# Row-tiled score products, kept dense weights, and normalisations moved between engines

**Trace summary.** How to read it: one execution, slowest core, us unless ns; L and a number is a source line. 1 busy time by engine, 2 the same in 40 slices (tenths; PEclk the granted TensorE clock), 3 DMA queues, 4 the chain that set the end, 5 groups by cost and what they waited for, 6 DMA issues and landing times.

```text
span 1794.5 us, 37887 instructions
## 1 busy us (share of the span) xinstructions
PE 1647.9 (92%) x11508; PEld 1350.7 (75%) x11508; DVE 1332.8 (74%) x2928; ACT 1115.0 (62%) x1955; POOL 604.5 (34%) x867
## 2 busy tenths in 40 slices
PE   5999999999999999948999999999998888989998
PEld 3666666666666666637988888898988888878987
DVE  7788889999999899846565655556566666677787
ACT  5887777777777777824555555555555655535453
POOL 4235544555555555423000000000002122687554
PEclk9999999999999999968999999999999999999999
DMA  5233433333333333426435444444435555799985
GB/s 194 89 111 120 130 117 123 124 128 124 121 112 129 118 121 119 139 76 215 165 129 169 138 160 150 142 154 138 164 118 189 181 181 179 241 312 302 305 284 179
DMA packets 213813, 286.53 MB, mean 160 GB/s; under 512 B 14204, under 2 KB 161660, under 8 KB 213756
## 3 DMA queue, kind: packets, MB, share of 16 engines
q1 hardware_dynamic: 193548, 244.38, 41.1%
q0 software_dynamic: 12288, 33.57, 5.5%
q10 hardware_dynamic: 7920, 7.87, 1.3%
HBM read 194.80 MB, written 90.96 MB: 159 GB/s over the span
## 4 chain that ended last, share of the span: by engine, by line
PE 43%; POOL 4%; issue 4%; DMA 2%; ACT 1%; DVE 1%; SPq 0%; DVEq 0%; ACTq 0%; POOLq 0%
PE y L1325 15%; PE gate L1305 13%; PE up L1305 13%; POOL picked L1233 3%; PE tp_e L1288 2%; ACT w_hi L1374 1%; POOL picked L1257 1%; DMA slot_rows<-stages,idx_s 1%; POOL slot_rows L261 0%; DVE h_full L1493 0%; DMA picked<-slot_rows,idx 0%; ACT h_hi L1398 0%; DMA stages<-xn_rows 0%; DVE res L1471 0%; DVE h_lo L1497 0%
## 5 line engine op out<-in xcount | busy, mean ns | idle before, releaser
L568 DVE TENSOR_REDUCE negm<-s_ps 128x2 f32<-128x512 f32 x512 | 327.9, 681 | 27.8 <-PE s_ps L804 27.4
L739 ACT ACTIVATE prob<-st_ps 128x512 f32<-128x512 f32 x512 | 283.6, 618 | 16.0 <-PE st_ps L814 14.4
L1219 POOL TENSOR_TENSOR w_lo<-w_raw,w_hi 128x1024 fp32r<-128x1024 f32 x15 | 35.6, 2373 | 654.5 <-ACT w_hi L1374 654.5
L804 PE MATMUL s_ps<-k_rows,q_rows 128*128 128x512 f32 x512 | 211.9, 468 | 42.9 <-DVE negm L568 33.4
L1325 PE MATMUL y<-w_hi,h_hi 128*128 128x256 f32 x824 | 240.1, 291 | 8.4 <-DVE h_lo L1497 8.4
L1398 ACT CAST h_hi<-h_full 128x512 fp32r<-128x512 f32 (+1 forms) x236 | 133.2, 564 | 178.4 <-DVE h_full L1493 178.3
L1325 PE MATMUL y<-w_lo,h_hi 128*128 128x256 f32 x824 | 239.6, 291 | 0.0
L1325 PE MATMUL y<-w_hi,h_lo 128*128 128x256 f32 x824 | 239.3, 290 | 0.0
L751 ACT CAST k_rows<-tp 64x512 fp32r<-64x512 f32 x256 | 149.1, 582 | 142.7 <-PE tp L793 139.5
L1497 DVE TENSOR_TENSOR h_lo<-h_full,h_hi 128x512 fp32r<-128x512 f32 (+1 forms) x236 | 177.6, 752 | 65.4 <-ACT h_hi L1398 65.4
L1392 ACT ACTIVATE act_g<-gate 128x512 f32<-128x512 f32 (+1 forms) x236 | 128.4, 544 | 155.8 <-PE up L1305 154.6
(11 more groups left out here) (195 smaller groups left out, 3611.4 us busy)
## 6 DMA issues: line engine op xcount, KB each, us to landing
w_raw<-in_L_ffn_ew SPq DMA_DIRECT2D x129, 512.0 KB, 4.4
w_raw<-in_L_ffn_sw SPq DMA_DIRECT2D x48, 512.0 KB, 6.1
slot_rows<-zeros SPq DMA_DIRECT2D x43, 512.0 KB, 3.1
c_in<-in_ctx SPq DMA_DIRECT2D x32, 512.0 KB, 3.4
rows<-slot_rows SPq DMA_DIRECT2D x28, 512.0 KB, 3.9
slot_rows<-y_out SPq DMA_DIRECT2D x28, 512.0 KB, 3.0
x_in<-in_x SPq DMA_DIRECT2D x32, 256.0 KB, 2.7
x_res<-in_x SPq DMA_DIRECT2D x32, 256.0 KB, 2.9
```

Of the source, the lines that this page charges most:

```text
L568: v.tensor_reduce(negm[:, j, mine], s_ps[:, a * HALF:(a + 1) * HALF].rearrange("p (h s) -> p h s", h=2), AX.X, ALU.max, negate=True).then_ ...
L739: a.activation(prob[:, s % 4, cols], st_ps[:, cols], ACT.Exp).then_inc(exp_done, 1)
L804: t.matmul(s_ps[:, a * HALF:(a + 1) * HALF], q_rows[:, pair, j * P:j * P + P], k_rows[p][:, 2 * pair:2 * pair + 2, :].rearrange("p a s -> ...
```

**Timings so far.**

- median of 3 runs: 1793.93 us (1793.04 to 1794.94)
- the profiled execution: 1796.32 us, span 1794.5 us
- TensorE clock granted, mean: 0.972
- TensorE busy: 1647.9 us (92%)
- VectorE busy: 1332.8 us (74%)
- ScalarE busy: 1115.0 us (62%)
- GpSimd busy: 604.5 us (34%)

**Computes.**

```python
def reference(x, ctx_2048, itok, b, sw1, sw2, sw3, ew1, ew2, ew3, rw, rb):
    # x (32, 256, 256), ctx (32, 256, 512), itok (32, 1); 16 heads of 16; 8 experts, top 2; hidden 512
    def xattn(memory, query, b, seq_len):
        k_mem, v_mem = jnp.split(memory, 2, axis=2)
        Q = split_heads(query, 16) * 16 ** (-0.5)
        logits = jnp.einsum('bhqd,bhkd->bhqk', Q, split_heads(k_mem, 16)) + b
        valid = (jnp.arange(S)[None, :] < seq_len[:, 0:1]).astype(jnp.float32)
        logits = logits + -1e12 * (1.0 - valid)[:, None, None, :]
        weights = jax.nn.softmax(logits, axis=-1)
        return merge_heads(jnp.einsum('bhqk,bhkd->bhqd', weights, split_heads(v_mem, 16)))

    def ffn(x):
        shared = (silu(x @ sw1) * (x @ sw2)) @ sw3
        probs = jax.nn.softmax(x @ rw + rb, axis=-1)
        w, idx = jax.lax.top_k(probs, 2)
        w = w / jnp.sum(w, axis=-1, keepdims=True)
        gates = sum(w[..., None] * one_hot(idx, 8), axis=-2)
        h = silu(x @ ew1[e]) * (x @ ew2[e])            # for each expert e
        return shared + sum_e(gates[..., e] * (h @ ew3[e]))

    x = x + xattn(ctx, layernorm(x), b, itok)
    return x + ffn(layernorm(x))
```

**Change tried.**

- `k_rows` has no zeros any more: both heads of a pair lie in the two halves of the partitions. A score product now takes the 64 rows of its head; products of the two halves follow each other in turn, and each half writes its own PSUM bank. The two 64x512 copies of `k_rows` become one of 128x512.
- The first normalisation (`x_in`) and the second (`xn`) go from VectorE to ScalarE, as activations with a scale and a bias; VectorE makes the biases (`shift1`, `shift2`).
- The residual sum `x2` goes from VectorE to GpSimd.
- In the expert phase the last shared tiles (from tile `KEPT` on) don't load and split their weights again, but use those in the two buffers.

```diff
--- before.py
+++ after.py
@@ -297,7 +297,7 @@
...
         k_tok = two("k_tok", [P, J, H, ROWS], F32R)
-        k_rows = two("k_rows", [P, H, S], F32R)
+        k_rows = two("k_rows", [P, PAIRS, S], F32R)
         q_rows = sb("q_rows", [P, PAIRS, S], F32R)
...
@@ -318,6 +318,8 @@
...
         rq = sb("rq", [P, J])
+        shift1 = sb("shift1", [P, J])
+        shift2 = sb("shift2", [P, J])
         beats = sb("beats", [P, J, E, E])
...
@@ -345,7 +347,6 @@
...
             sem, "const_ready key_ready zero_ready masks_zero bias_ready".split())
-        k_around = two_sems(sem, "k_around")
         k_zero, k_ones, q_zero, v_zero, v_ones = map(sem, "k_zero k_ones q_zero v_zero v_ones".split())
...
@@ -359,6 +360,7 @@
...
             sem, "s_done max_done m_hi_ready m_ready st_done exp_done pv_done".split())
+        shift1_ready, shift2_ready = sem("shift1_ready"), sem("shift2_ready")
         ve2_ready, rec_ready, att_done, x2_done, xn_done, logit_done, logit_ready = map(
...
@@ -367,10 +369,7 @@
...
 
-        k_own = [[t[hh * ROWS:(hh + 1) * ROWS].rearrange("p (a t) s -> p a t s", t=2)[:, :, hh, :] for hh in range(2)]
-                 for t in k_rows]
-        k_other = [[t[(1 - hh) * ROWS:(2 - hh) * ROWS].rearrange("p (a t) s -> p a t s", t=2)[:, :, hh, :] for hh in range(2)]
-                   for t in k_rows]
+        half = [slice(hh * ROWS, (hh + 1) * ROWS) for hh in range(2)]
         c_k = [t[:, :, 0:sh.D].rearrange("p j (h e) -> p j h e", e=DH) for t in c_in]
...
@@ -483,6 +482,11 @@
...
                 if prev:
+                    hold(pool, passed_pool, att_done, J * b)
+                    hold(pool, passed_pool, res_ld, 16 * b)
+                    hold(pool, passed_pool, x2_st, 16 * (b - 1))
+                    hold(pool, passed_pool, xn_done, J * (b - 1))
+                    g.tensor_tensor(x2[:], att[:].rearrange("p j h e -> p j (h e)"), x_res[:], ALU.add).then_inc(x2_done, 1)
                     hold(pool, passed_pool, ln2_stats, J * b)
...
@@ -563,7 +567,7 @@
...
                 for a in range(2):
-                    mine = slice(R * g + 2 * a, R * g + 2 * a + 2)
+                    mine = slice(R * g + a, R * g + R, 2)
                     dve.wait_ge(s_done, 2 * (U * b + u) + a + 1)
...
@@ -614,6 +618,7 @@
...
                         v.reciprocal(rec[:, j, :], o_heads[j][:, :, DH]).then_inc(rec_ready, 1)
+                    wait_for(dve, x2_done, b - 1)
                     for j in range(J):
...
@@ -622,16 +627,12 @@
...
 
-                if prev:
-                    dve.wait_ge(att_done, J * b)
-                    dve.wait_ge(res_ld, 16 * b)
-                    wait_for(dve, x2_st, 16 * (b - 1))
-                    v.tensor_tensor(x2[:], att[:].rearrange("p j h e -> p j (h e)"), x_res[:], ALU.add).then_inc(x2_done, 1)
                 place(3)
...
                     dve.wait_ge(rstd1_ready, b + 3)
+                    hold(dve, passed_dve, qf_ready, J * (b + 2))
                     v.tensor_scalar(rq[:], rstd1[:], q_scale[:, bass.ds(b + 2, 1)], None, ALU.mult).then_inc(rq_ready, 1)
...
@@ -639,9 +640,7 @@
...
                     dve.wait_ge(rq_ready, b + 3)
-                    for j in range(J):
-                        v.tensor_scalar(x_in[p][:, j, :], x_in[p][:, j, :], mv1[:, j, 0:1], rq[:, j:j + 1],
-                                        ALU.subtract, ALU.mult).then_inc(qf_ready, 1)
+                    v.scalar_tensor_tensor(shift1[:], mv1[:, :, 0], -1.0, rq[:], ALU.mult, ALU.mult).then_inc(shift1_ready, 1)
 
...
@@ -653,10 +652,7 @@
...
                     dve.wait_ge(rstd2_ready, b)
-                    wait_for(dve, xn_st, 16 * (b - 1))
-                    for j in range(J):
-                        v.tensor_scalar(xn[:, j, :], x2[:, j, :], mv2[:, j, 0:1], rstd2[:, j:j + 1],
-                                        ALU.subtract, ALU.mult).then_inc(xn_done, 1)
+                    v.scalar_tensor_tensor(shift2[:], mv2[:, :, 0], -1.0, rstd2[:], ALU.mult, ALU.mult).then_inc(shift2_ready, 1)
                 place(5)
...
@@ -712,8 +708,6 @@
...
                 v.memset(q_tok[1][:].bitcast(F32), 0.0).then_inc(q_zero, 1)
-                for hh in range(2):
-                    v.memset(k_other[1][hh].bitcast(F32), 0.0).then_inc(k_around[1], 1)
 
...
@@ -747,9 +741,7 @@
...
                         act.wait_ge(k_turned, QB * (b + 1) + n + 1)
-                        for hh in range(2):
-                            a.copy(k_own[1 - p][hh][:, 2 * n:2 * n + 2, :],
-                                   tp[hh * ROWS:(hh + 1) * ROWS, 0, :].rearrange("p (a s) -> p a s", s=S)).then_inc(k_rows_ready, 1)
+                        a.copy(pairs(k_rows[1 - p], n), tp[:, 0, :]).then_inc(k_rows_ready, 1)
                     if s % 2 == 1 and nxt:
...
@@ -760,6 +752,17 @@
...
                         a.copy(pairs(qm_rows, n), tp[:, 1, :]).then_inc(qm_rows_ready, 1)
+                    if s == 4 and nxt2:
+                        act.wait_ge(shift1_ready, b + 3)
+                        for j in range(J):
+                            a.activation(x_in[p][:, j, :], x_in[p][:, j, :], ACT.Identity, bias=shift1[:, j:j + 1],
+                                         scale=rq[:, j:j + 1]).then_inc(qf_ready, 1)
+                    if s == 5 and prev:
+                        act.wait_ge(shift2_ready, b)
+                        wait_for(act, xn_st, 16 * (b - 1))
+                        for j in range(J):
+                            a.activation(xn[:, j, :], x2[:, j, :], ACT.Identity, bias=shift2[:, j:j + 1],
+                                         scale=rstd2[:, j:j + 1]).then_inc(xn_done, 1)
                     if s == 0 and prev:
...
@@ -771,15 +774,11 @@
...
             act.wait_ge(zero_ready, 1)
-            for hh in range(2):
-                for k in range(0, PAIRS, ZT):
-                    a.copy(k_other[0][hh][:, k:k + ZT, :],
-                           zeros[(1 - hh) * ROWS:(2 - hh) * ROWS, :].rearrange("p (a s) -> p a s", s=S)).then_inc(k_around[0], 1)
             for p in range(2):
...
                     a.copy(v_cols[p][:].rearrange("p j h c -> p (j h c)")[:, cols], zeros[:]).then_inc(v_zero, 1)
-            pipeline(act, iteration, -1)
+            pipeline(act, iteration, -2)
 
...
@@ -796,24 +795,30 @@
...
                 g, j = u // J, u % J
-                pe.wait_ge(k_rows_ready, 2 * QB * b + 2 * g + 2)
+                pe.wait_ge(k_rows_ready, QB * b + g + 1)
                 pe.wait_ge(q_rows_ready, QB * b + g + 1)
...
                     pair = 2 * g + a
-                    wait_for(pe, max_done, 2 * (U * b + u) - 1 + a)
-                    t.matmul(s_ps[:, a * HALF:(a + 1) * HALF], q_rows[:, pair, j * P:j * P + P],
-                                    k_rows[p][:, 2 * pair:2 * pair + 2, :].rearrange("p a s -> p (a s)"),
-                                    start=True, stop=True).then_inc(s_done, 1)
+                    for hh in range(2):
+                        if a == 0:
+                            wait_for(pe, max_done, 2 * (U * b + u) - 1 + hh)
+                        c0 = hh * HALF + a * S
+                        last = t.matmul(s_ps[:, c0:c0 + S], q_rows[half[hh], pair, j * P:j * P + P],
+                                        k_rows[p][half[hh], pair, :], start=True, stop=True)
+                        if a == 1:
+                            last.then_inc(s_done, 1)
 
...
                 pe.wait_ge(qm_rows_ready, QB * b + u // 2 + 1)
-                for hh in range(2):
-                    wait_for(pe, exp_done, 2 * (U * b + u) - 1 + hh)
-                    for kt in range(J):
+                for kt in range(J):
+                    for hh in range(2):
+                        if kt == 0:
+                            wait_for(pe, exp_done, 2 * (U * b + u) - 1 + hh)
                         c0 = (hh * J + kt) * S
-                        last = t.matmul(st_ps[:, c0:c0 + S], k_rows[p][:, 2 * u + hh, kt * P:kt * P + P],
-                                        qm_rows[:, u, :], start=True, stop=True)
-                    last.then_inc(st_done, 1)
+                        last = t.matmul(st_ps[:, c0:c0 + S], k_rows[p][half[hh], u, kt * P:kt * P + P],
+                                        qm_rows[half[hh], u, :], start=True, stop=True)
+                        if kt == J - 1:
+                            last.then_inc(st_done, 1)
 
...
@@ -832,7 +837,7 @@
...
                 q = 1 - p
-                k_is, q_is, m_is = 2 * QB * (b + 1), QB * (b + 1), QB * b
+                k_is, q_is, m_is = QB * (b + 1), QB * (b + 1), QB * b
 
...
@@ -852,10 +857,6 @@
...
 
-                if cur and not prev:
-                    pe.wait_ge(k_around[1], 2)
-
-
                 def turns0():
...
@@ -865,7 +866,7 @@
...
                         pe.wait_ge(q_tok_ready, 4 * (b + 2))
-                        pe.wait_ge(k_rows_ready, k_is + 2)
+                        pe.wait_ge(k_rows_ready, k_is + 1)
                         turn(q_tok[q], 0, 0, q_turned)
...
```

(83 more changed lines are left out.)

**Effect.** The kernel now needs 4.6% more time.

The changed kernel takes 1876.85 us (median of 4 runs, 1870.67 to 1884.97) against 1793.72 us before. The ratio is 1.0455, with a 95% interval of 1.0434 to 1.0476: slower by 4.5%, where 1745 us was forecast, with a range up to 1782.

A forecast was written before the change was run, and what follows sets the result against it. The prediction took VectorE to bound the attention stretch and TensorE the shared tiles. Its sum was 1794 - 39 (attention) - 7 (kept weights) - 2 (setup) = 1746 us; it predicted 1745 us, range 1695 to 1782.

The forecast's parts named there:

- VectorE sets the pace, and the change takes 1.55 us a batch off it, 1.25 after collisions with GpSimd: Attention stretch: sum and normalisations leaving VectorE save 1.9 us a batch, shifts add 0.35, a collision 0.3; about 39 us altogether.
- Two terms: VectorE's chain in attention: the residual sum taken off saves 0.68 us; a new collision with GpSimd's sum gives back 0.3 us.
- ScalarE loses copies and gains four activations, which is about even: Attention stretch, ScalarE: losing half of its k_rows copies and gaining four activations should be about even.
- Products in the two halves run at the same time, which takes some 3 us a batch off TensorE: Attention score matmuls: overlapping halves save as much as half of each 464 ns, some 3 us a batch.
- TensorE gets shorter, so VectorE stays the bound and the time falls: Attention stretch: TensorE, the next limit, shortens by some 3 us a batch, so VectorE's 1.25 us a batch counts.
- The sum on GpSimd takes 1.3 us, early enough: Attention stretch: GpSimd's residual sum should take 1.3 us, like its other 128x512 operation, early enough for the statistics behind it.
- Kept weights give 7 us: Shared tiles, TensorE-bound: without loads and splits only idle time such as 9 of 100 us can shrink; 7 us taken.
- The setup gets 2 us shorter: Setup: it loses the key padding, estimated at 2 us.
- The strongest way to the other side: Attention: without overlap, 16 more score matmuls cost TensorE up to 3 us a batch; about 1815 us; chance of slower 0.09.

**Why the prediction was wrong.**

**The main cause.** The second normalisation (`xn`) was moved into ScalarE's program, and TensorE waits for it. Of all that the change does, taking back this alone brings the kernel from 1876.85 to 1795.91 us, the time of before: 81 us. ScalarE makes `xn` behind an exponential and two copies of the same step. TensorE's next instruction, in order, is the transpose of `xn`, so it stops 1.39 us in every batch. With 31 batches that is 43 us. The next scores come late, and VectorE's maxima wait for them: its idle time before them rose from 5.7 to 66.3 us in 350 us. The granted clock makes the larger part of what follows. Its mean over the attention phase was 0.82 in the changed kernel and 0.91 with `xn` taken back; in the low stretches it is at 0.50 (526 to 536 us, behind one of the stops), where 1.00 and 0.50 stand for the levels of 2.4 and 1.2 GHz. Between these two kernels TensorE has the same 6198 matmuls from the first to the last exponential. It is busy 745.6 us for them against 694.6, and idle 87.9 us against 57.5, so of 81 us some 51 are slower matmuls and 30 are idle time. That the clock carries a good part of the loss was also shown by adding matmuls to the changed kernel: at a clock of 1.00 it took 1837.12 us, 40 us less, although it did more. (There the stop for `xn` was shorter too, 0.65 us, so not all of the 40 us need be the clock.)

**Step by step.**

- *VectorE sets the pace, and the change takes 1.55 us a batch off it, 1.25 after collisions with GpSimd.* The sum came out right. From the first to the last exponential VectorE was busy 652.0 us before and 608.9 after, 1.4 us a batch. But it stopped setting the pace, so they were worth nothing. Two terms were mis-sized and made up for each other in part. The residual sum was read from one instance at 0.68 us; its mean was 0.96, and yet moving it took only 0.3 us a batch off VectorE (649.9 us with row tiling alone, 639.5 with the sum on GpSimd and the normalisations on VectorE), because other operations of VectorE got longer beside it. With the first normalisation on ScalarE too it was 631.3 us, another 0.3 us a batch less, and with `xn` there as well 608.9 us, 0.7 us a batch less.
- *ScalarE loses copies and gains four activations, which is about even.* This is the step that failed. As a sum of busy time it was near enough: 577.6 us in the attention phase before, 564.5 after. But ScalarE was judged by its load, not by where in its program the result that TensorE wants next would stand. On VectorE, with `xn` alone taken back, its two operations take 0.73 us and are done at 521.05 us, just before TensorE comes at 521.20; on ScalarE they take 1.11 us and come behind two copies, which hold them back from 522.82 to 523.76 us. TensorE waits 18.1 us for them in 350 us, against 0.5 us. The Trainium skill, "Trainium Architecture — The Big Picture", in its section "The five engines, in one table", says that VectorE is up to about 3 times faster at simple arithmetic for each element; the trace has the same direction and a ratio of 1.5 for a pair of these 128x256 operations.
- *Products in the two halves run at the same time, which takes some 3 us a batch off TensorE.* Right in kind: four 64-row products of 256 columns take 0.50 us, where two 128-row products of 512 took 0.73. The Trainium skill, "TensorE: Matmul & The Clock Gate", in "Part 3: Packing small matmuls — row/col tiling", says that small matmuls given different tiles of the array run in it concurrently; the trace agrees. The size was too large for the products it was read from: 0.23 us for each of 8 pairs is 1.8 us a batch at full clock.
- *TensorE gets shorter, so VectorE stays the bound and the time falls.* Here the forecast left the clock out. With the row tiling as the only change the granted clock from 45 to 400 us fell from 0.99 to 0.89, and the kernel took 1802.04 us, 0.3% more than before. TensorE was busy 687.8 us in its attention phase, against 690.8 before, and a value product took 448 ns on average instead of 401: it gave most of the shorter products back in slower ones.
- *The order of the products* was not in the forecast at all. A maximum's bank used to be filled while VectorE read the other; now it is complete only after both are free. With keys padded as before and both normalisations on ScalarE, the new order, width and banks took 1908.80 us against 1883.93 with the old: 25 us. What they cost in a kernel with row tiling wasn't measured.
- *The sum on GpSimd takes 1.3 us, early enough.* Right: it took 1.26 us, and with it on GpSimd and both normalisations on VectorE the kernel took 1793.12 us, so its place there cost nothing that shows in the time.
- *Kept weights give 7 us.* From the last exponential to the end the two profiled kernels that loaded every tile's weights took 1018.1 and 1022.9 us, and the six that kept them 1013.5 to 1016.9. That is 1 to 9 us less: the forecast lies in it, but the scatter is as large as the term.
- *The setup gets 2 us shorter.* Right: the first exponential started at 33.1 us instead of 35.1.
- *The strongest way to the other side* was that the halves don't overlap, at 1815 us. They do overlap; the loss came by another way and was four times as large (83 us against 21).

**What stays open.** With `xn` on VectorE the changed kernel still has the sum and the first normalisation off VectorE, row tiling and the kept weights, and gains nothing (ratio 1.0000, 0.9985 to 1.0014). VectorE is busy 20.8 us less than before from the first to the last exponential, but idle 31.5 us more: in 350 us it waits 23.5 us for scores before its maxima against 5.7, TensorE waits 25.4 us for VectorE as well, and the clock is 0.92. The order of the products and the lower clock may both bear on this; their shares weren't measured. A version with the old order of waits and row tiling wasn't tried. Nor was `xn` on ScalarE ahead of the two copies: that the place in the program, and not the longer operations, makes TensorE wait is read from the timeline. And without row tiling the same moves cost as much (1883.93 us) at a clock of 0.94, so there more of the loss is waiting; why the two kernels come out alike isn't known.

**What to carry to other kernels.**

Before moving an operation to an engine with time to spare, look up who takes its result next and what stands ahead of it in the new engine's program. A result that another engine waits for in order must be ready when that engine comes to it. Here 1.4 us of lateness in a batch cost 2.6 us a batch, while the moves with slack (the residual sum to GpSimd, the first normalisation to ScalarE) left the kernel at 1796 us, the time of before. Less work on TensorE is no gain by itself when another engine sets the pace: with shorter products as the only change the granted clock fell from 0.99 to 0.89, and the time was no better (1802.04 us). And moving an operation to GpSimd doesn't free its whole time on VectorE: with row tiling the residual sum took 0.91 us on VectorE, and without it VectorE was busy only 0.3 us a batch less.

**What the runs showed of the hardware.**

- Row-tiled products went with a lower granted clock over a whole phase: 0.99 before, 0.89 with them as the only change, 0.81 with the moves on top. More products, over all 128 rows, raised it to 1.00 and shortened the kernel by 40 us. Idle time of TensorE doesn't explain this alone: the changed kernel with 128-row products put back was idle more (44.8 of 350 us from 300 us on, against 38.3) at a higher clock (0.93 against 0.81). Whether it is the shorter products or the 64 rows wasn't separated.
- While a GpSimd operation on 128x512 elements runs (1.25 to 1.30 us), a small operation of VectorE with operands in SBUF can be held up. One of 128x32 took 0.76 us beside the sum in the changed kernel, and the next of the same size 0.18 us; the mean of the first was 759 ns there and 178 ns before. The maxima, which read PSUM, kept to a mean of 681 to 684 ns.

```profile
515.69 1.25 POOL L489 TENSOR_TENSOR x<-att,x_res 128x512 f32<-128x512 f32 x1
...
516.24 0.76 DVE L227 SCALAR_TENSOR_TENSOR jump_past<-jump,past 128x32 f32<-128x32 f32 x1
...
516.92 0.18 DVE L228 TENSOR_TENSOR row<-at,cur 128x32 f32<-128x32 f32 x1
```
